# A two-layer vision tower: weight loads moved behind the first attention, and attention values as products of single heads

## The chip, the cores and the metric

The kernel runs on one core of one Trainium2 chip. The metric is the device time of one execution in microseconds, as the median of several runs. One further execution was taken with the profiler; its rows are what the prediction reads.

## The reference

Sixteen images of 96 x 96 pixels are cut into 36 patches each, so there are 576 tokens of width 256. All arithmetic is float32.

```python
h = patches @ W_proj.T + b_proj + pos_emb
h = layernorm(h + attn0(h))     # 16 heads of 16, 4 key/value heads, rope, causal; then silu(out @ W1.T) @ W2.T
h = layernorm(h + bitlinear_ffn(h))   # ternary w_fc (1024 x 256) and w_proj, plus a gated low-rank term, relu squared
h = layernorm(h + attn1(h))     # 16 heads of 16, rope, causal, then @ Wout
h = layernorm(h + moe(h))       # 8 experts, one for each token, and a shared expert
```

In both attentions a head's output is softmax(q k / 4) v over the 36 tokens of one image. In the first one, four query heads share one head of keys and values.

## The kernel before

Tokens lie along the free axis in two halves of 288. Each engine runs its own stream of instructions, written out by hand, and waits on named semaphores. The stages follow each other: embedding, first attention, first MLP (`first_up`, `down`), the ternary preparation with its transposes (`transpose_ternary`), the ternary MLP, second attention, router and shared expert, eight expert slots, and the last norm.

An attention works on sets of four images, four sets in each layer; `n` counts them, 0 to 3 in the first attention and 4 to 7 in the second (`SETS` is 4). For each set PE runs four steps. `scores(n)` (L1229) writes the scores of 16 heads by 4 images into four PSUM banks. `weights(n)` (L1241) transposes the exponentials in 16 blocks of 128 x 128, four to a PSUM bank of a ring of two banks (4 and 5); ACT copies each bank to `pT` (`weights_in`, L557). `values(n)` (L1258) multiplies them with `v17`, in which each head has 16 columns of values and a column of ones, so that the product brings the softmax's sum along, into banks 6 and 7. `heads(n)` (L1269) transposes the divided output back into the ring. DVE runs `scores_max(n)` (the maximum, L808, and two subtractions, L816), and `scores_norm(n)` (a reciprocal, L824, and one product, L827). ACT runs `softmax_exp(n)` (L549), and `heads_out(n)` (L562).

PE's order in an attention is fixed: `scores(0)`, `scores(1)`, `weights(0)`, `values(0)`, `weights(1)`, `scores(2)`, `heads(0)`, `values(1)`, `scores(3)`, `weights(2)`, `heads(1)`, `values(2)`, another stage's step, `weights(3)`, `heads(2)`, `values(3)`. In the first attention that other step is `first_chunks()`, the first four pieces of the MLP (L1353), which wait for the weights `w1` and for both subtractions of set 3. `scores(n)` waits for both subtractions of set n-1, since they share the banks.

DVE's order around them is `scores_max(2)`, `scores_norm(1)`, `ternary_scale` of `w_fc` (L747 and three small steps, first attention alone), `scores_max(3)`, `scores_norm(2)`. On ACT, `v_in_grouped(1)` (L528) copies the values of the images 8 to 15 out of PSUM, between `weights_in(0)` and `softmax_exp(1)`; `keys_in(0, 1)` (L569) follows `weights_in(1)`, and `scores(2)` waits for it.

In `values` a block of `pT` has the weights of two heads, one on partitions 0 to 35 and one on 64 to 99. `v17` holds zeros where a head's partitions meet the other head's columns:

```python
last = mm(ps[64 * q:64 * q + 64, 6 + r, h * (HD + 1):(h + 2) * (HD + 1)],
          pflat[:, at:at + 64], v17[:, q, 2 * s + r, h:h + 2, :], start=True, stop=True)
```

A set has 32 such products. A float32 product stands in the trace as two records of MATMUL and two of LDWEIGHTS, a transpose as one of each.

The loads of the weights are issued by SP in program order (L363 to L391). The large expert tile `ex` is lent to other tiles until the experts arrive: `w1` and `fc_nat` (w_fc) lie in the part that holds the patches before, so their loads, and all behind them in SP's queue, wait for the embedding (`embedded`).

Of the kernel before, what the change touches and what calls it, by code (L numbers as in the profile page):

```python
# [7 lines left out]
ALU = mybir.AluOpType  # L8
# [7 lines left out]
P = 128  # L16
# [5 lines left out]
D = 256  # L22
# [25 lines left out]
VSIZE = 2 * (IMAGES // 2) * 16 * (HD + 1)  # L48
# [14 lines left out]
def program(nc, patches, w_patch, patch_bias, pos, qkv0, w1, w2, w_fc, w_proj, u, v, fast_b, gate, qkv1, w_out,  # L63
            ln_w, ln_b, ln_w_row, ln_b_row, router, experts, shared, consts, out):
    ctx = ExitStack()
    with ctx:
# [27 lines left out]
        v17 = vflat.rearrange("p (q r h d) -> p q r h d", q=2, r=IMAGES // 2, h=16)  # L94
# [3 lines left out]
        w1_sb = under(6, 0, DC, HID)  # L98
        fc_nat = under(6, DC * HID, HC, D)
# [5 lines left out]

        fcT = sb("fcT", [P, DC, HID], F32R)
# [19 lines left out]
        pflat = late[:, 2560:2560 + 32 * SEQ + 32]  # L126
        pT = pflat[:, 0:32 * SEQ].rearrange("p (t q i) -> p t q i", t=16, q=2)
# [96 lines left out]
        v_again = sem("v_again")  # L224
# [39 lines left out]
        vb_zero = sem("vb_zero")  # L264
        v_ones = sem("v_ones")
        p_pad = sem("p_pad")
# [96 lines left out]
        def _(sp):  # L363
# [11 lines left out]
            for dst, src in ((u_sb[:], u), (v_sb[:], v), (fb_sb[:], fast_b),  # L375
                             (gate_sb[:], gate), (lnw[:], ln_w), (lnb[:], ln_b), (router_sb[:], router)):
                sp.dma_start(dst, src).then_inc(L["small"], 16)
            sp.dma_start(proj_nat, w_proj).then_inc(L["proj"], 16)
            sp.dma_start(w2_sb[:], w2).then_inc(L["w2"], 16)
            sp.wait_ge(embedded, 4)  # L380
            sp.dma_start(w1_sb, w1).then_inc(L["w1"], 16)
            sp.dma_start(fc_nat, w_fc).then_inc(L["fc"], 16)
            sp.dma_start(qkv1_sb[:], qkv1).then_inc(L["qkv1"], 16)
            sp.dma_start(wo_sb[:], w_out).then_inc(L["wo"], 16)
            sp.dma_start(sh[:], shared).then_inc(L["shared"], 16)
            for e in (0, 1, 2, 6, 7, 3, 4, 5):
# [26 lines left out]
        def _(pool):  # L413
            nc.gpsimd.memset(hT[:, :, TOK:PAD], 0.0).then_inc(pads_zero, 1)
            nc.gpsimd.memset(qT[:, :, TOK:PAD], 0.0).then_inc(pads_zero, 1)
            nc.gpsimd.memset(vflat, 0.0).then_inc(vb_zero, 1)
            nc.gpsimd.memset(soft[:, :, :, SEQ:64].rearrange("p n h j -> p (n h) j"), 0.0).then_inc(vb_zero, 1)
            nc.gpsimd.memset(mhalf, -0.5).then_inc(consts_set, 1)
            nc.gpsimd.memset(pflat[:, 32 * SEQ:], 1.0).then_inc(p_pad, 1)
            pool.wait_ge(consts_set, 1)  # L420
            pool.wait_ge(vb_zero, 2)
            pool.wait_ge(p_pad, 1)
            for hh in range(2):
                nc.gpsimd.memset(v17[64 * hh:64 * hh + 64, :, :, hh:16:2, HD:HD + 1].rearrange(
                    "p q r h d -> p (q r) h d"), 1.0).then_inc(v_ones, 1)
                pool.wait_ge(v_ones, hh + 1)
# [27 lines left out]
            pool.wait_ge(up_done, 4 * HC)  # L454
            pool.wait_ge(mid_ready, 4 * HC)
            nc.gpsimd.memset(vflat[:, 0:512], 0.0).then_inc(v_again, 1)
            pool.wait_ge(v_again, 1)
            for hh in range(2):
                nc.gpsimd.memset(v17[64 * hh:64 * hh + 64, 0, 0:2, hh:16:2, HD:HD + 1], 1.0).then_inc(v_ones, 1)
                pool.wait_ge(v_ones, hh + 3)  # L460
# [49 lines left out]
        def _(act):  # L510
# [7 lines left out]
            def v_in_grouped(H):  # L518

                if H == 0:  # L520
                    act.wait_ge(v_ones, 2)
                act.wait_ge(ring_full, ring[("v", 0, H)] + 1)
                for q in range(2):
                    for hh in range(2):
                        src = ps[64 * q:64 * q + SEQ, ring_bank("v", 0, H), 0:4 * KVW].rearrange("p (a c) -> p a c", c=HD)
                        dst = v17[64 * hh:64 * hh + SEQ, q, 4 * H:4 * H + 4, :, 0:HD].rearrange(
                            "p r (k b e) d -> p (r k) b e d", k=4, b=2)
                        last = nc.scalar.activation(dst[:, :, :, hh, :],  # L528
                                                    src.unsqueeze(2).to_broadcast([SEQ, 16, 2, HD]), ACT.Copy)
                last.then_inc(ring_free, 1)  # L530

            def v_in(s):

                if s == 0:
                    act.wait_ge(v_ones, 4)
# [1164 lines left out]
```

## Time and profile before

| what | value |
|---|---|
| median of 3 runs | 295.57 us (292.48 to 296.58) |
| the profiled execution, its own time | 294.24 us |
| its span, first to last instruction | 292.3 us |
| mean granted clock of TensorE | 0.959 |
| PE busy, share of the span | 86% |
| DVE, ACT, POOL busy | 52%, 33%, 15% |
| moved by DMA | 28.25 MB |

The profiled execution's time is its span and 1.9 us around it. It lies 0.45% below the median. A busy PE need not run at its peak: the share counts records from start to modelled end.

### The profile page before, as it was taken

What the parts mean: (1) busy time and instruction counts of PE and PEld (TensorE: products, weight loads), DVE (VectorE), ACT (ScalarE), POOL (GpSimd) and SP (SyncE); (2) the same over time, 40 slices, a digit from 0 to 9 for tenths busy, and PEclk for the clock granted to TensorE, in tenths of its full rate; (3) what the DMA queues carried; (4) which work ended last, traced back from release to release, by engine and by line L of the source; (5) the groups of instructions that cost most, each with busy time, mean ns of one, the idle gap of its engine ahead of it and who ended that gap; (6) DMA issues with size and microseconds to landing.
All of it is one profiled execution on the core that took longest, in us unless ns stands there. A gap on an engine that the chain in (4) does not pass through costs nothing.

```text
span 292.3 us, 5737 instructions
## 1 busy us (share of the span) xinstructions
PE 250.9 (86%) x2336; PEld 178.1 (61%) x2336; DVE 151.6 (52%) x328; ACT 97.1 (33%) x215; POOL 43.0 (15%) x65
## 2 busy tenths in 40 slices
PE   4999757999999777988997899789997999999850
PEld 2776646887778574985656678568772434444530
DVE  0156765856775664647498662775542211113165
ACT  1153741544202683801547362014111222332100
POOL 8000000010001152721000000220610021111202
PEclk9999997999999995999999999799899999999995
DMA  7937980000000000009600000895123001000132
GB/s 241 369 164 290 431 360 4 2 4 0 2 0 0 0 2 0 0 3 377 269 2 2 2 6 0 328 338 128 54 80 94 0 20 36 20 18 18 38 81 81
DMA packets 10345, 28.25 MB, mean 97 GB/s; under 512 B 2064, under 2 KB 7696, under 8 KB 8656
## 3 DMA queue, kind: packets, MB, share of 16 engines
q1 hardware_dynamic: 8640, 24.87, 23.6%
q0 software_dynamic: 672, 1.64, 1.7%
q10 hardware_dynamic: 1008, 1.38, 1.4%
q8 instruction: 19, 0.31, 0.5%
q14 instruction: 6, 0.05, 0.1%
HBM read 24.60 MB, written 3.28 MB: 95 GB/s over the span
## 4 chain that ended last, share of the span: by engine, by line
PE 72%; DVE 9%; issue 7%; ACT 7%; POOL 1%; DMA 1%; POOLq 0%; DVEq 0%
PE ps L1563 10%; PE ps L1326 6%; PE ps L1353 6%; PE ps L1486 5%; PE ps L1258 5%; PE ps L1182 5%; PE ps L1586 4%; PE ps L1155 4%; PE ps L1241 4%; PE ps L1493 4%; ACT late L557 2%; PE ps L1229 2%; PE ps L1210 2%; PE ps L1220 2%; PE ps L1576 2%
## 5 line engine op out<-in xcount | busy, mean ns | idle before, releaser
L1563 PE MATMUL ps<-ex,soft 128*64 x64 | 30.4, 599 | 1.3 <-ACT soft L694 1.3
L1565 PE MATMUL ps<-ex,soft 128*64 128x512 f32 x64 | 30.4, 600 | 0.0
L1112 DVE SCALAR_TENSOR_TENSOR big<-big,ps 128x512 f32<-128x512 f32 x8 | 5.5, 688 | 36.8 <-ACT big L701 36.8
L1258 PE MATMUL ps<-ex,late 128*64 128x34 f32 x512 | 17.1, 227 | 5.4 <-issue 4.9
L1258 PEld LDWEIGHTS ps<-ex,late 128*64 128x64 f32 x512 | 16.1, 140 | 6.9 <-issue 6.0
L557 ACT ACTIVATE late<-ps 128x288 f32<-128x288 f32 x32 | 13.1, 411 | 16.1 <-PE ps L1241 15.7
L1241 PE MATMUL ps<-cst,soft 128*128 128x128 f32 x128 | 17.8, 281 | 0.8 <-ACT ex L542 0.3
L1155 PE MATMUL ps<-ex 128*128 128x288 f32 x48 | 14.3, 462 | 4.3 <-DMA ex<-in_patches 4.3
L1486 PE MATMUL ps<-hT,sh 128*128 128x288 f32 x64 | 17.8, 439 | 0.0
L1353 PE MATMUL ps<-oT,ex 128*128 128x288 f32 x64 | 16.3, 411 | 0.5 <-ACT oT L562 0.5
L1241 PEld LDWEIGHTS ps<-cst,soft 128*128 128x128 f32 x128 | 13.8, 142 | 3.9 <-ACT late L557 2.4
L1563 PEld LDWEIGHTS ps<-ex,soft 128*64 128x64 f32 x64 | 8.0, 136 | 13.4 <-issue 12.5
L1586 PE MATMUL ps<-ex,oT 128*64 x64 | 15.5, 385 | 0.8 <-ACT oT L710 0.8
L1326 PE MATMUL ps<-big,w_sb 128*128 128x288 f32 x64 | 15.8, 406 | 0.0
L502 POOL DMA_INDIRECT routed<-big,yidx x8 | 7.7, 962 | 55.0 <-ACT big L719 55.0
L1588 PE MATMUL ps<-ex,oT 128*64 128x256 f32 x64 | 15.5, 385 | 0.0
L1486 PEld LDWEIGHTS ps<-hT,sh 128*128 128x128 f32 x64 | 13.0, 206 | 3.7
L1155 PEld LDWEIGHTS ps<-ex 128*128 128x128 f32 x48 | 10.3, 220 | 7.4 <-DMA ex<-in_w_patch 4.3
L808 DVE TENSOR_REDUCE small<-ps 128x32 f32<-128x1152 f32 x8 | 10.9, 1357 | 7.2 <-PE ps L1229 7.2
L1353 PEld LDWEIGHTS ps<-oT,ex 128*128 128x128 f32 x64 | 11.9, 190 | 3.9 <-ACT oT L562 0.7
L1326 PEld LDWEIGHTS ps<-big,w_sb 128*128 128x128 f32 x64 | 12.1, 190 | 3.2
L963 DVE TENSOR_TENSOR r_lo<-ex,r_hi 128x288 fp32r<-128x288 f32 x16 | 10.6, 704 | 6.5 <-POOL ex L452 6.5
(196 smaller groups left out, 507.5 us busy)
## 6 DMA issues: line engine op xcount, KB each, us to landing
ex<-in_experts SPq DMA_DIRECT2D x8, 1536.0 KB, 11.8
ex<-in_patches SPq DMA_DIRECT2D x6, 288.0 KB, 5.8
sh<-in_shared SPq DMA_DIRECT2D x1, 1536.0 KB, 12.9
slot_in<-late SPq DMA_DIRECT2D x8, 128.5 KB, 11.4
soft<-slot_in SPq DMA_DIRECT2D x8, 128.5 KB, 2.3
ex<-in_w_proj SPq DMA_DIRECT2D x1, 1024.0 KB, 6.9
w_sb<-in_w SPq DMA_DIRECT2D x1, 1024.0 KB, 8.8
ex<-in_w SPq DMA_DIRECT2D x1, 1024.0 KB, 6.2
```

The source lines that it names most:

```text
L557: nc.scalar.activation(pT[:, 4 * r:4 * r + 4, :, :], src, ACT.Copy).then_inc(ring_free, 1)
L1155: last = mm(ps[:, 4 + 2 * H + m, 0:HALF], wp_sb[:, k, m * P:(m + 1) * P], pat_sb[:, k, cols(H)], start=(k == 0), stop=(k == PC - 1))
L1182: last = mm(ps[:, raw_bank(n, i), 0:HALF], w[:, k, i * P:(i + 1) * P], hT[:, k, cols(H)], start=(k == 0), stop=(k == DC - 1))
L1241: last = tr(into[:, j * P:(j + 1) * P], soft[:, n % 2, 2 * t:2 * t + 2, :].rearrange("p a b -> p (a b)"), ident)
L1258: last = mm(ps[64 * q:64 * q + 64, 6 + r, h * (HD + 1):(h + 2) * (HD + 1)], pflat[:, at:at + 64], v17[:, q, 2 * s + r, h:h + 2, :], start= ...
L1326: last = mm(ps[:, model(n, H) + m, 0:HALF], w[:, k, m * P:(m + 1) * P], src[:, k, cols(H)], start=(k == 0), stop=(k == depth - 1))
L1353: last = mm(ps[:, i % 4, 0:HALF], w1_sb[:, k, m * P:(m + 1) * P], oT[:, k, cols(H)], start=(k == 0), stop=(k == DC - 1))
L1486: last = mm(ps[:, up_bank(i, g), 0:HALF], sh[:, at + k * INNER + m * P:at + k * INNER + (m + 1) * P], hT[:, k, cols(H)], start=(k == 0), s ...
L1563: mm(into[0:PART, :], xsT[:, s % 2, k, 0:PART], ex[:, bass.ds(expert[s] * EW + begin, INNER)], start=(k == 0), stop=(k == DC - 1))
L1565: last = mm(into[PART:SLOT, :], xsT[:, s % 2, k, PART:SLOT], ex[:, s * EW + begin:s * EW + begin + INNER], start=(k == 0), stop=(k == DC - 1))
L1586: mm(bank(6)[0:PART, 0:D], hmT[:, s % 2, k, 0:PART], ex[:, bass.ds(expert[s] * EW + begin, D)], start=(k == 0), stop=(k == IC - 1))
L1588: last = mm(bank(6)[PART:SLOT, 0:D], hmT[:, s % 2, k, PART:SLOT], ex[:, s * EW + begin:s * EW + begin + D], start=(k == 0), stop=(k == IC ...
```

## The change

Two things are changed. First, the loads. `w_fc` goes to the tile `sh` of the shared expert and `w1` to the place that `fcT` takes later; both are unused until then, and both loads are issued at the start, in the places in SP's queue where `w_proj` and `w2` were. SP then waits for `o_done`, the end of `values(3)`, and issues `w2`, `w_proj`, `qkv1`, `w_out` and the experts 0 and 1. The shared expert's load follows when the four groups of transposes of `w_fc` are done (`tern_done`), and the other experts as before.

Second, the values. Each product takes one head's weights (36 partitions, 36 columns) with one head's 17 columns, on partitions 0 to 35 or 64 to 99, and writes 36 partitions from 0 or 64 of bank 6 or 7, by the half of the partitions. A set has 64 products in place of 32. `v17` has half the columns and no zeros, and in the first attention the four heads of a group read the same columns; the memsets and waits that kept the zeros and ones are gone. The transposes take 100 of 128 partitions and columns (`ROWS`). `scores_norm` makes one product for each of the two banks, and `o_norm` counts twice.

```diff
--- before.py
+++ after.py
-VSIZE = 2 * (IMAGES // 2) * 16 * (HD + 1)
+VSIZE = 2 * (IMAGES // 2) * 8 * (HD + 1)
+ROWS = 64 + SEQ
 VAT = 2 * EW - VSIZE
...
         vflat = under(4, VAT, 1, VSIZE).rearrange("p o n -> p (o n)")
-        v17 = vflat.rearrange("p (q r h d) -> p q r h d", q=2, r=IMAGES // 2, h=16)
+        v17 = vflat.rearrange("p (q r h d) -> p q r h d", q=2, r=IMAGES // 2, h=8)
...
-        w1_sb = under(6, 0, DC, HID)
-        fc_nat = under(6, DC * HID, HC, D)
+        fc_nat = sh[:, 0:HC * D].rearrange("p (a b) -> p a b", a=HC)
...
+        w1_sb = nc.alloc_sbuf_tensor_at("w1_sb", [P, DC, HID], F32, offset=next_place())
         fcT = sb("fcT", [P, DC, HID], F32R)
         w2_sb = nc.alloc_sbuf_tensor_at("w2_sb", [P, HC, D], F32, offset=next_place())
...
-        pflat = late[:, 2560:2560 + 32 * SEQ + 32]
-        pT = pflat[:, 0:32 * SEQ].rearrange("p (t q i) -> p t q i", t=16, q=2)
+        pT = late[:, 2560:2560 + 32 * SEQ].rearrange("p (t q i) -> p t q i", t=16, q=2)
...
                              (gate_sb[:], gate), (lnw[:], ln_w), (lnb[:], ln_b), (router_sb[:], router)):
                 sp.dma_start(dst, src).then_inc(L["small"], 16)
+            sp.dma_start(fc_nat, w_fc).then_inc(L["fc"], 16)
+            sp.dma_start(w1_sb[:], w1).then_inc(L["w1"], 16)
+            sp.wait_ge(o_done, SETS)
+            sp.dma_start(w2_sb[:], w2).then_inc(L["w2"], 16)
             sp.dma_start(proj_nat, w_proj).then_inc(L["proj"], 16)
-            sp.dma_start(w2_sb[:], w2).then_inc(L["w2"], 16)
-            sp.wait_ge(embedded, 4)
-            sp.dma_start(w1_sb, w1).then_inc(L["w1"], 16)
-            sp.dma_start(fc_nat, w_fc).then_inc(L["fc"], 16)
             sp.dma_start(qkv1_sb[:], qkv1).then_inc(L["qkv1"], 16)
             sp.dma_start(wo_sb[:], w_out).then_inc(L["wo"], 16)
-            sp.dma_start(sh[:], shared).then_inc(L["shared"], 16)
-            for e in (0, 1, 2, 6, 7, 3, 4, 5):
+            for e in (0, 1, None, 2, 6, 7, 3, 4, 5):
+                if e is None:
+                    sp.wait_ge(tern_done, 4)
+                    sp.dma_start(sh[:], shared).then_inc(L["shared"], 16)
+                    continue
                 if e == 2:
                     sp.wait_ge(down_done, 8)
                 if e == 3:
...
-            nc.gpsimd.memset(vflat, 0.0).then_inc(vb_zero, 1)
-            nc.gpsimd.memset(soft[:, :, :, SEQ:64].rearrange("p n h j -> p (n h) j"), 0.0).then_inc(vb_zero, 1)
+            nc.gpsimd.memset(soft[:, :, :, SEQ:64].rearrange("p n h j -> p (n h) j"), 0.0).then_inc(soft_zero, 1)
             nc.gpsimd.memset(mhalf, -0.5).then_inc(consts_set, 1)
-            nc.gpsimd.memset(pflat[:, 32 * SEQ:], 1.0).then_inc(p_pad, 1)
+            nc.gpsimd.memset(v17[:, :, :, :, HD:HD + 1].rearrange("p q r h d -> p (q r) h d"), 1.0).then_inc(v_ones, 1)
             pool.wait_ge(consts_set, 1)
-            pool.wait_ge(vb_zero, 2)
-            pool.wait_ge(p_pad, 1)
-            for hh in range(2):
-                nc.gpsimd.memset(v17[64 * hh:64 * hh + 64, :, :, hh:16:2, HD:HD + 1].rearrange(
-                    "p q r h d -> p (q r) h d"), 1.0).then_inc(v_ones, 1)
-                pool.wait_ge(v_ones, hh + 1)
...
-            pool.wait_ge(up_done, 4 * HC)
-            pool.wait_ge(mid_ready, 4 * HC)
-            nc.gpsimd.memset(vflat[:, 0:512], 0.0).then_inc(v_again, 1)
-            pool.wait_ge(v_again, 1)
-            for hh in range(2):
-                nc.gpsimd.memset(v17[64 * hh:64 * hh + 64, 0, 0:2, hh:16:2, HD:HD + 1], 1.0).then_inc(v_ones, 1)
-                pool.wait_ge(v_ones, hh + 3)
             for n in range(2, 4):
                 rsqrt(n)
...
             def v_in_grouped(H):
...
                 for q in range(2):
                     for hh in range(2):
-                        src = ps[64 * q:64 * q + SEQ, ring_bank("v", 0, H), 0:4 * KVW].rearrange("p (a c) -> p a c", c=HD)
-                        dst = v17[64 * hh:64 * hh + SEQ, q, 4 * H:4 * H + 4, :, 0:HD].rearrange(
-                            "p r (k b e) d -> p (r k) b e d", k=4, b=2)
-                        last = nc.scalar.activation(dst[:, :, :, hh, :],
-                                                    src.unsqueeze(2).to_broadcast([SEQ, 16, 2, HD]), ACT.Copy)
+                        src = ps[64 * q:64 * q + SEQ, ring_bank("v", 0, H), 0:4 * KVW].rearrange(
+                            "p (r k d) -> p r k d", r=4, k=4)
+                        last = nc.scalar.activation(v17[64 * hh:64 * hh + SEQ, q, 4 * H:4 * H + 4, 0:4, 0:HD], src,
+                                                    ACT.Copy)

             def v_in(s):

-                if s == 0:
-                    act.wait_ge(v_ones, 4)
...
-                        dst = v17[64 * hh:64 * hh + SEQ, q, 2 * s:2 * s + 2, hh:16:2, 0:HD]
+                        dst = v17[64 * hh:64 * hh + SEQ, q, 2 * s:2 * s + 2, :, 0:HD]
...
-                    src = bank(ring_bank("p", n, r)).rearrange("p (t q i) -> p t q i", t=4, q=2)[:, :, :, 0:SEQ]
-                    nc.scalar.activation(pT[:, 4 * r:4 * r + 4, :, :], src, ACT.Copy).then_inc(ring_free, 1)
+                    src = bank(ring_bank("p", n, r))[0:ROWS].rearrange(
+                        "p (t q i) -> p t q i", t=4, q=2)[:, :, :, 0:SEQ]
+                    nc.scalar.activation(pT[0:ROWS, 4 * r:4 * r + 4, :, :], src, ACT.Copy).then_inc(ring_free, 1)
...
             def scores_norm(n):
-                o17 = ps[:, 6:8, 0:16 * (HD + 1)].rearrange("p r (h d) -> p r h d", d=HD + 1)
+                o17 = ps[0:ROWS, 6:8, 0:16 * (HD + 1)].rearrange("p b (x d) -> p b x d", d=HD + 1)
                 dve.wait_ge(o_done, n + 1)
-                link(V.reciprocal(srec.rearrange("p (r h) -> p r h", r=2).unsqueeze(3), o17[:, :, :, HD:HD + 1]))
+                link(V.reciprocal(srec[0:ROWS].rearrange("p (b x) -> p b x", b=2).unsqueeze(3), o17[:, :, :, HD:HD + 1]))
                 if n >= 2:
                     dve.wait_ge(ring_full, ring[("o", n - 2)] + 1)
-                V.tensor_tensor(osb[:, n % 2, :, :].rearrange("p r (h d) -> p r h d", d=HD), o17[:, :, :, 0:HD],
-                                srec.rearrange("p (r h) -> p r h", r=2).unsqueeze(3).to_broadcast([P, 2, 16, HD]),
-                                ALU.mult).then_inc(o_norm, 1)
+                into = osb[0:ROWS, n % 2, :, :].rearrange("p r (x b d) -> p (r x) b d", x=8, b=2)
+                for hh in range(2):
+                    V.tensor_tensor(into[:, :, hh, :], o17[:, hh, :, 0:HD],
+                                    srec[0:ROWS, 16 * hh:16 * hh + 16].unsqueeze(2).to_broadcast([ROWS, 16, HD]),
+                                    ALU.mult).then_inc(o_norm, 1)
...
-                        last = tr(into[:, j * P:(j + 1) * P],
-                                  soft[:, n % 2, 2 * t:2 * t + 2, :].rearrange("p a b -> p (a b)"), ident)
+                        last = tr(into[0:ROWS, j * P:j * P + ROWS],
+                                  soft[0:ROWS, n % 2, 2 * t:2 * t + 2, :].rearrange("p a b -> p (a b)")[:, 0:ROWS],
+                                  ident[0:ROWS, 0:ROWS])
...
             def values(n):
                 s = n % SETS
                 pe.wait_ge(ring_free, max(ring[("p", n, 3)] + 1, values_at(n)))
-                pe.wait_ge(p_pad, 1)
                 if n:
-                    pe.wait_ge(o_norm, n)
+                    pe.wait_ge(o_norm, 2 * n)
                 for r in range(2):
                     for c in range(DC):
                         for g in range(4):
                             t = 4 * g + 2 * r + c
-                            h = 8 * c + 2 * g if n >= SETS else 4 * g + 2 * c
-                            for q in range(2):
-                                at = (2 * t + q) * SEQ
-                                last = mm(ps[64 * q:64 * q + 64, 6 + r, h * (HD + 1):(h + 2) * (HD + 1)],
-                                          pflat[:, at:at + 64], v17[:, q, 2 * s + r, h:h + 2, :],
-                                          start=True, stop=True)
+                            x = 4 * c + g if n >= SETS else 2 * g + c
+                            at = (8 * r + x) * (HD + 1)
+                            for hh in range(2):
+                                rows = slice(64 * hh, 64 * hh + SEQ)
+                                for q in range(2):
+                                    last = mm(ps[64 * q:64 * q + SEQ, 6 + hh, at:at + HD + 1], pT[rows, t, q, :],
+                                              v17[rows, q, 2 * s + r, x if n >= SETS else x // 2, :],
+                                              start=True, stop=True)
                 last.then_inc(o_done, 1)
...
             def heads(n):
-                pe.wait_ge(o_norm, n + 1)
+                pe.wait_ge(o_norm, 2 * n + 2)
                 into = bank(ring_place("o", n))
                 for r in range(2):
                     for c in range(DC):
                         at = c * 2 * P + r * P
-                        last = tr(into[:, at:at + P], osb[:, n % 2, r, c * P:(c + 1) * P], ident)
+                        last = tr(into[:, at:at + ROWS], osb[0:ROWS, n % 2, r, c * P:(c + 1) * P],
+                                  ident[0:ROWS, 0:ROWS])
                 last.then_inc(ring_full, 1)
```

## Rows read from the trace of the kernel before

**Rows 1.** The page: busy time of the engines, and the chain that ended last.
```profile
PE 250.9 (86%) x2336; PEld 178.1 (61%) x2336; DVE 151.6 (52%) x328; ACT 97.1 (33%) x215; POOL 43.0 (15%) x65
...
PE 72%; DVE 9%; issue 7%; ACT 7%; POOL 1%; DMA 1%; POOLq 0%; DVEq 0%
```

**Rows 2.** The page: the DMA queue that carries instructions; packets, MB, share of 16 engines.
```profile
q8 instruction: 19, 0.31, 0.5%
```

**Rows 3.** Windows: each engine's busy us (instructions), PE clock, DMA share, GB/s.
```profile
30.00:40.00 10.00, 7.27 (x161) 6.13 (x162) 6.29 (x10) 6.94 (x14) 0.00 (x0) 1.00 1.03 431
40.00:50.00 10.00, 6.54 (x187) 5.26 (x173) 5.65 (x6) 1.76 (x3) 0.00 (x0) 0.83 0.29 118
```

**Rows 4.** Timeline of PE in the first attention; start, us, line, tiles, [idle before <-releaser].
```profile
32.05 1.54 PE L1258 MATMUL ps<-ex,late 128*64 128x34 f32 x47
35.07 0.67 PE L1258 MATMUL ps<-ex,late 128*64 128x34 f32 x17 [1.48 <-issue]
35.66 2.25 PE L1241 MATMUL ps<-cst,soft 128*128 128x128 f32 x16
39.04 0.65 PE L1220 MATMUL ps<-mask_bf 128*128 128x288 bf16 x4 [1.13 <-ACT ex L569]
39.62 0.89 PE L1229 MATMUL ps<-ex,big 32*36 32x72 f32 x64
40.44 0.66 PE L1269 MATMUL ps<-cst,late 128*128 128x128 f32 x4
41.02 0.77 PE L1258 MATMUL ps<-ex,late 128*64 128x34 f32 x19
45.25 1.80 PE L1258 MATMUL ps<-ex,late 128*64 128x34 f32 x45 [3.46 <-issue]
46.99 1.14 PE L1220 MATMUL ps<-mask_bf 128*128 128x288 bf16 x4
48.06 1.27 PE L1229 MATMUL ps<-ex,big 32*36 32x72 f32 x64
...
54.37 4.15 PE L1353 MATMUL ps<-oT,ex 128*128 128x288 f32 x16
```

**Rows 5.** Timeline of SP: the first load that waits for the embedding.
```profile
22.53 0.33 SPq L381 DMA_DIRECT2D ex<-in_w  x1
```

**Rows 6.** DMA issues: tile, engine, KB, median us from issue to landing.
```profile
w_sb<-in_w SPq DMA_DIRECT2D x1, 1024.0 KB, 8.8
```

**Rows 7.** Timeline of PE in the second attention.
```profile
165.03 0.89 PE L1229 MATMUL ps<-ex,big 32*36 32x72 f32 x64
165.85 0.66 PE L1269 MATMUL ps<-cst,late 128*128 128x128 f32 x4
166.44 2.06 PE L1258 MATMUL ps<-ex,late 128*64 128x34 f32 x64
```

**Rows 8.** Timeline of PE from the first MLP on.
```profile
63.25 4.15 PE L1353 MATMUL ps<-oT,ex 128*128 128x288 f32 x16
...
76.20 11.80 PE L1326 MATMUL ps<-big,w_sb 128*128 128x288 f32 x48
...
92.38 1.91 PE L1391 MATMUL ps<-cst,ex 128*128 128x128 f32 x16
```

**Rows 9.** Timeline of DVE in the first attention.
```profile
47.49 0.69 DVE L827 TENSOR_TENSOR late<-ps,small 128x512 f32<-128x512 f32 x1
48.10 2.27 DVE L747 TENSOR_REDUCE small<-ex 128x8 f32<-128x2048 f32 x1
...
50.89 1.36 DVE L808 TENSOR_REDUCE small<-ps 128x32 f32<-128x1152 f32 x1
52.28 1.42 DVE L816 TENSOR_TENSOR soft<-ps,small 128x576 f32<-128x576 f32 x2
```

**Rows 10.** Timeline of ACT, first attention, values copied out of PSUM.
```profile
32.28 2.47 ACT L528 ACTIVATE ex<-ps 36x512 f32<-36x512 f32 x4 [0.76 <-PE ps L1192]
```

**Rows 11.** Timeline of ACT, second attention, the same copy.
```profile
149.58 1.58 ACT L542 ACTIVATE ex<-ps 36x256 f32<-36x256 f32 x4 [0.40 <-PE ps L1210]
```

More of the change, by code:

```diff
@@ L223, in program @@
         roped = sem("roped")
-        v_again = sem("v_again")
         k_roped = sem("k_roped")
@@ L263, in program @@
         r_out = sem("r_out")
-        vb_zero = sem("vb_zero")
         v_ones = sem("v_ones")
-        p_pad = sem("p_pad")
+        soft_zero = sem("soft_zero")
         mask_ready = sem("mask_ready")
@@ L520, in v_in_grouped @@
                 if H == 0:
-                    act.wait_ge(v_ones, 2)
+                    act.wait_ge(v_ones, 1)
                 act.wait_ge(ring_full, ring[("v", 0, H)] + 1)
@@ L812, in scores_max @@
                 if n == 0:
-                    dve.wait_ge(vb_zero, 2)
+                    dve.wait_ge(soft_zero, 1)
                 for h in range(2):
```

## The prediction

> **What bounds the kernel now.** I read the chain that ended last first: PE holds 72% of it, DVE 9%, and 7% is "issue", time in which the waiting engine waited for nothing that the profile shows [rows 1]. So what shortens PE's stream, or its idle time, counts. Next I looked for large idle times of PE with "issue" as cause. In the first attention there are two, both in the middle of a run of equal products in `values`, where the program has no wait: 1.48 us in set 0, and 3.46 us in set 1 [rows 4]. Set 1 therefore takes from 41.02 to 46.99, 5.97 us; the same 64 records took 2.06 us without a gap in the second attention [rows 7].
>
> What PE lacks there is instructions. A queue that carries only instructions moved 0.31 MB in 19 packets [rows 2]. PE has 2336 matmuls and 2336 weight loads [rows 1], so if the queue is mostly PE's, a packet is 4672 / 19 = 246 instructions. Between the end of the first gap (35.07) and the start of the second (41.02 + 0.77 = 41.79) PE ran 17 + 16 + 4 + 64 + 4 + 19 = 124 matmuls and as many weight loads, 248 instructions [rows 4]: one packet. The windows show why packets were late: the DMA engines were busy at a share of 1.03, at 431 GB/s, from 30 to 40 us, and still at 0.29 from 40 to 50 us, and PE's clock was 0.83 there [rows 3]. The traffic is what SP began to issue at 22.53 us, when the embedding was done [rows 5].
>
> The Trainium skill ("Runtime: NRT & Kernel Launch", section "Instruction fetch mechanics") says that PE gets its instructions in blocks of 256 by DMA and that crossing a block is mostly hidden. The 248 between the gaps agree with the block; the 3.46 us do not agree with hidden. By that sentence alone the gaps would have another cause and the loads could move without any gain; that is rival D.
>
> **The loads.** Gone from the first attention are `w1`, `w_fc`, `qkv1`, `w_out`, the shared expert and two experts. `w1` and `w_fc` take the place of `w_proj` and `w2` at the start, byte for byte, so I cost the embedding at nothing. The terms for the first attention, from its own rows:
>
> - The first gap, 1.48 us, goes. ACT would have held part of it: its copy in `v_in_grouped(1)` ended at 32.28 + 2.47 = 34.75 [rows 10], and the exponentials for `weights(1)` are queued behind it. The copy now writes 256 elements in place of 512, which the second attention shows at 1.58 us for four [rows 11], 0.9 us less. So `scores(2)`, now at 39.04, should start near 37.55: 1.5 us.
> - The second gap: `values(1)` falls from 5.97 to about 2.05 us, 3.9 us. `scores(3)` then waits about 0.1 us for the subtractions of set 2, so 3.8 us.
> - The slow clock behind the gap goes. `scores(3)` ran from 46.99 to 49.33 (2.34 us), `scores(2)` from 39.04 to 40.51 (1.47 us) [rows 4]: 0.9 us.
> - A stall passes to DVE. Between `values(1)` and the subtractions of set 3 it has the division (about 1.25 us, below), `ternary_scale` with its small steps (48.10 to 50.89, 2.79 us), the maximum (1.36 us) and the subtractions (1.42 us) [rows 9]: 6.85 us with the steps between. PE's way is `scores(3)` 1.47, `weights(2)` about 2.3, `heads(1)` 0.6 and `values(2)` 2.05, 6.4 us. `first_chunks` waits for both, so 0.5 us is given back.
>
> That makes 1.5 + 3.8 + 0.9 - 0.5 = 5.7 us: `first_chunks`, at 54.37 now [rows 4], near 48.7.
>
> The loads come back behind `o_done` at 63.25 (old time). `w2` is wanted at 76.20, 12.95 us later [rows 8]; it landed 8.8 us after its issue with others around it [rows 6], and it is now first in its queue. `w_proj`, second, is wanted by DVE at about the same point: two loads of 1.05 MB at 431 GB/s are 5 us. The cost is nothing as long as `first_up` covers it; without the cover it is what the landing exceeds 12.95 us. PE's instructions are safe from the same traffic: from 63.25 to 92.38 it runs some 120 matmuls, about one packet in 29 us, while the slowest packet seen took at most 10.2 us (35.07 to 45.25, counted from the end of the gap before). The shared expert's load follows the transposes of `w_fc`, about 100 us before its use, and SP passes that wait long before the one in front of expert 2 (`down_done`), so nothing behind it is later.
>
> **The products.** No row shows 64-row products with 36 columns of weights and 17 moving. Before, a record in `values` cost about 2.0 / 64 = 31.3 ns (2.06 us less the tail of the last) with 64 columns of weights [rows 7]. In `scores` a record with 36 columns of weights, 72 moving, and partitions that alternate, cost (165.85 - 165.03) / 64 = 12.8 ns [rows 7]. Scaled by columns of weights the first gives 17.6 ns. There are now 128 records in a set: 1.64 us at 12.8 ns, 4.0 us at an unchanged 31.3 ns. I take 16 ns, 2.05 us, nearest to the `scores` row, since these products alternate between partition halves too. Then `values` itself gains nothing.
>
> The Trainium skill speaks against this part: "TensorEngine Tiling (Array Packing)", section "Instruction Overhead", says that a matmul carries some 60 cycles, so that one with a single moving column takes as long as one with 60. The `scores` row's 12.8 ns, for 72 columns in each of two passes, lies below 60 cycles at 2.4 GHz (25 ns), so between tiles the rule does not bind there; no row has 17 columns. At 25 ns, an estimate from that page, a set would take 3.2 us and the total would be about the time before.
>
> **The small terms.** A 128 x 128 transpose costs about 110 ns in a stream (1.91 us for 16 with a tail [rows 8]); at 100 columns I estimate 86 ns. With the ring of two banks, half of a set's 16 lie on the path: 0.2 us a set, and 0.1 us for a `heads`. In the first attention only the last set and `heads(2)`, `heads(3)` show it (0.3 us), in the second all four sets and the last `heads` (0.9 us). `scores_norm` makes two products of 256 in place of one of 512, 0.69 us [rows 9]; I estimate 0.42 us each, 0.15 us more, on the path once, at the end of the second attention; set 4's division also stands ahead of the rotation of the second half's keys on DVE, which takes another 0.2 us. Second attention: 0.9 - 0.35 = about 0.5 us. POOL loses memsets and ACT a wait, for nothing: both were done long before their readers.
>
> **Sum.** 5.7 + 0.3 + 0.5 = 6.5 us from the profiled execution's 294.24 us: 287.7 us. That execution lies 0.45% below the median of 295.57 us; on its scale 289.0 us.
>
> **The rivals.**
>
> A. The new record costs what the old one does, 31.3 ns, by the overhead of a small product. Then each set takes 4.0 us, 2.0 us more than a set without gaps. The first attention loses all it gained and about 0.5 us (gaps and clock give 6, four sets take about 6.5); the second loses 4 x 2.0 less 1.2 of small terms and slack, 6.8 us: 301.5, on the median's scale 303 us. It is slower from about 23 ns a record on. For it: 17 columns is the smallest product of the kernel. Against it: the 12.8 ns of `scores`. Halfway, at 23 to 25 ns, the two parts cancel: 296 us.
>
> C. Instructions stay the limit. `values` now holds 256 instructions in 2.05 us, a whole packet. Without traffic the fastest shown is `scores`, `heads` and `values`, 264 instructions from 165.03 to 168.50, 3.5 us, without a gap [rows 7]; so a packet may take up to that. A gap of half the difference, 0.7 us, in each of 8 sets gives back 5.6 us: 293.3, scaled 294.6 us.
>
> D. The gaps are not from the loads and stay. Then only small terms and the copy remain, about 1.2 us: 293, scaled 294.4 us. Against it: in the second attention, with no bulk loads beside it, no set has such a gap.
>
> E. The loads disturb the first MLP, `w2` landing behind the 6.3 MB of its group: 15 us at 431 GB/s and 2 us more, 4 us over the cover: 291.7, scaled 293 us. Against it: first in, first landed so far.
>
> **How the numbers follow.** The forecast has 0.58, A 0.13, the halfway case 0.09, C 0.11, D 0.05, E 0.04. The forecast's own range is 287 to 291.5 us: its low end is 12.8 ns a record (0.4 us in the five sets that are on the path), its high end a leftover gap of 2 us. From 286 to 298 us all but A and some tails are inside, so that is the range. Two per cent, 5.9 us, is about what a measurement of this kernel can tell from no change; the forecast is near it, and three quarters of its chance lie beyond. Faster: 0.75 x 0.58 and a little of E, 0.45. Slower: A, 0.13. Same: 0.42.
>
> **What would show it.** After: no gap over 0.3 us by "issue" in the first attention; the DMA share near zero from 25 us to the end of `values(3)`, and near one for some 15 us after; clock 1.0 all through the first attention; `first_chunks` near 48.7 us, held by DVE's subtractions; 128 records of a set in 1.6 to 2.3 us. A set of 3 us or more, new gaps inside `values`, or a wait for `w2` before `down` would make the prediction wrong.

## The result, and the profile after

The changed kernel takes 301.09 us (median of 4 runs, 299.9 to 301.92) against 294.61 us (292.48 to 296.58) for the kernel before: a ratio of 1.0218, 95% interval 1.0132 to 1.0305. It is slower, though the interval leaves open whether by as much as 2%; the forecast was 289.0 us and faster. Ratios leave out runs more than 1.5% above the fastest of their kernel, while medians and ranges are of all runs, because several kernels here differ from run to run by their clock, and that is part of the finding.

Four lines of the page, to be held against [rows 1, 2] and the mean clock of 0.959 before. PEclk is the granted TensorE clock in 40 equal slices, in tenths:

```profile
PE 258.8 (87%) x2848; PEld 183.4 (61%) x2848; DVE 153.2 (51%) x336; ACT 94.4 (32%) x215; POOL 38.1 (13%) x59
...
PEclk9999855768999978997999559959799999999995
...
q8 instruction: 23, 0.38, 0.5%
...
PE 79%; DVE 8%; ACT 5%; issue 4%; DMA 1%; POOL 1%; POOLq 0%; DVEq 0%
```

"Issue" fell from 7% of the chain to 4%, the way that was forecast, but the clock fell to a mean of 0.884. The instruction queue carries 4 packets more for 1024 instructions more: 256 a packet. The windows, against [rows 3], show where the clock and the loads went:

```profile
30.00:40.00 10.00, 7.37 (x249) 5.70 (x246) 6.04 (x11) 5.52 (x13) 0.00 (x0) 0.76 0.02 3
40.00:50.00 10.00, 9.92 (x271) 7.98 (x269) 9.20 (x13) 3.98 (x9) 0.00 (x0) 0.50 0.01 2
50.00:60.00 10.00, 8.85 (x128) 6.85 (x121) 6.58 (x18) 3.67 (x10) 0.00 (x0) 0.72 0.02 5
60.00:70.00 10.00, 8.56 (x147) 6.63 (x148) 2.77 (x7) 1.98 (x6) 1.31 (x3) 0.66 0.45 151
70.00:80.00 10.00, 9.50 (x42) 7.33 (x41) 5.48 (x14) 4.08 (x11) 0.00 (x0) 1.00 1.02 424
```

The last three numbers of a row are the granted clock, the DMA share and GB/s. The DMA engines are idle in the first attention (0.01 to 0.02) and full in the first MLP (1.02): the loads moved. But from 40 to 50 us TensorE ran at its lower level, 1.2 GHz, throughout, and for more than half of the 20 us after that. PE's timeline in the first attention, against [rows 4, 8]:

```profile
31.57 1.32 PE L1247 MATMUL ps<-ex,late 36*36 36x17 f32 x128
34.07 0.86 PE L1228 MATMUL ps<-cst,soft 100*100 100x100 f32 x8 [1.19 <-ACT soft L533]
35.09 1.55 PE L1228 MATMUL ps<-cst,soft 100*100 100x100 f32 x8 [0.16 <-ACT late L542]
37.77 1.12 PE L1207 MATMUL ps<-mask_bf 128*128 128x288 bf16 x4 [1.12 <-ACT ex L554]
...
40.88 2.49 PE L1247 MATMUL ps<-ex,late 36*36 36x17 f32 x128
...
49.31 2.04 PE L1247 MATMUL ps<-ex,late 36*36 36x17 f32 x121
52.28 0.32 PE L1247 MATMUL ps<-ex,late 36*36 36x17 f32 x7 [0.93 <-issue]
52.53 5.67 PE L1343 MATMUL ps<-oT,w_sb 128*128 128x288 f32 x16
...
60.65 0.90 PE L1247 MATMUL ps<-ex,late 36*36 36x17 f32 x81
62.81 0.91 PE L1247 MATMUL ps<-ex,late 36*36 36x17 f32 x47 [1.25 <-issue]
63.66 6.92 PE L1343 MATMUL ps<-oT,w_sb 128*128 128x288 f32 x16
```

Set 0's products took 1.32 us, less than any value I had allowed. Then PE waits 1.19 us for the exponentials and transposes them, and the clock falls inside the second eight transposes, which begin at 35.09 (1.55 us; the eight before took 0.86). From there the same work costs up to twice as much: `scores(2)` begins at 37.77, 1.27 us earlier than before, but set 1's products take 2.49 us, and the MLP's first pieces 5.67 and 6.92 us where they took 4.15. Two gaps by issue are left, 0.93 and 1.25 us, though SP issues no load between 9.96 and 63.78 us. The second attention repeats it: a gap of 0.51 us, and 16 transposes in 2.98 us behind it:

```profile
162.99 1.09 PE L1247 MATMUL ps<-ex,late 36*36 36x17 f32 x103 [0.50 <-ACT late L542]
164.60 0.43 PE L1247 MATMUL ps<-ex,late 36*36 36x17 f32 x25 [0.51 <-issue]
164.96 2.98 PE L1228 MATMUL ps<-cst,soft 100*100 100x100 f32 x16
```

### The profile page after: what moved, and what is told of

The parts are those of the page before. It is cut to its first block, busy times and chain, and to the rows that moved or that the text cites. A ratio compares the mean times of both kernels' runs of the same rounds, so it can differ in the third digit from the quotient of the medians.

```text
span 299.0 us, 6759 instructions
## 1 busy us (share of the span) xinstructions
PE 258.8 (87%) x2848; PEld 183.4 (61%) x2848; DVE 153.2 (51%) x336; ACT 94.4 (32%) x215; POOL 38.1 (13%) x59
## 4 chain that ended last, share of the span: by engine, by line
PE 79%; DVE 8%; ACT 5%; issue 4%; DMA 1%; POOL 1%; POOLq 0%; DVEq 0%
PE ps L1553 10%; PE ps L1343 7%; PE ps L1476 7%; PE ps L1316 6%; PE ps L1169 5%; PE ps L1228 5%; PE ps L1576 4%; PE ps L1247 4%; PE ps L1142 4%; PE ps L1483 4%; PE ps L1421 3%; PE ps L1216 2%; PE ps L1436 2%; PE ps L1207 2%; PE ps L1197 2%
## 5 line engine op out<-in xcount | busy, mean ns | idle before, releaser
L1343 PE MATMUL ps<-oT,w_sb 128*128 128x288 f32 x64 | 20.6, 489 | 0.5 <-ACT oT L547 0.5
L1228 PE MATMUL ps<-cst,soft 100*100 100x100 f32 x128 | 18.4, 302 | 2.2 <-ACT soft L533 1.2
L1476 PE MATMUL ps<-hT,sh 128*128 128x288 f32 x64 | 20.2, 482 | 0.0
L1343 PEld LDWEIGHTS ps<-oT,w_sb 128*128 128x128 f32 x64 | 14.7, 234 | 5.4 <-ACT oT L547 0.7
L1228 PEld LDWEIGHTS ps<-cst,soft 100*100 100x100 f32 x128 | 14.5, 156 | 5.4 <-ACT late L542 2.4
L1476 PEld LDWEIGHTS ps<-hT,sh 128*128 128x128 f32 x64 | 14.5, 232 | 4.3
L542 ACT ACTIVATE late<-ps 100x288 f32<-100x288 f32 x32 | 12.7, 410 | 14.2 <-PE ps L1228 13.8
L1247 PE MATMUL ps<-ex,late 36*36 36x17 f32 x1024 | 14.2, 199 | 3.3 <-issue 2.7
L793 DVE TENSOR_REDUCE small<-ps 128x32 f32<-128x1152 f32 x8 | 10.9, 1357 | 11.0 <-PE ps L1216 11.0
L1247 PEld LDWEIGHTS ps<-ex,late 36*36 36x36 f32 x1024 | 13.0, 135 | 5.1 <-issue 3.9
L950 DVE TENSOR_TENSOR r_lo<-ex,r_hi 128x288 fp32r<-128x288 f32 x16 | 11.3, 753 | 5.9 <-POOL ex L446 5.9
```

The source lines that it names most:

```text
L542: nc.scalar.activation(pT[0:ROWS, 4 * r:4 * r + 4, :, :], src, ACT.Copy).then_inc(ring_free, 1)
L1228: last = tr(into[0:ROWS, j * P:j * P + ROWS], soft[0:ROWS, n % 2, 2 * t:2 * t + 2, :].rearrange("p a b -> p (a b)")[:, 0:ROWS], ident[0:RO ...
L1247: last = mm(ps[64 * q:64 * q + SEQ, 6 + hh, at:at + HD + 1], pT[rows, t, q, :], v17[rows, q, 2 * s + r, x if n >= SETS else x // 2, :], st ...
L1343: last = mm(ps[:, i % 4, 0:HALF], w1_sb[:, k, m * P:(m + 1) * P], oT[:, k, cols(H)], start=(k == 0), stop=(k == DC - 1))
L1476: last = mm(ps[:, up_bank(i, g), 0:HALF], sh[:, at + k * INNER + m * P:at + k * INNER + (m + 1) * P], hT[:, k, cols(H)], start=(k == 0), s ...
```

## The experiments

Two theories at first. The clock theory: the loads pay, and the new products leave TensorE at its lower level, where the rest of the stage runs slowly. The load theory: the first MLP pays for the loads. Later a third question came up, whether instructions that come late limit the products as well (rival C).

The DMA records of the traces answer one part of it at once. Each gap by issue of 0.5 us or more inside `values` or `scores`, in every trace kept here, ends 1.2 to 1.6 us after one packet of 16 KB on the instruction queue has landed. In the kernel before, packets landed at 33.69 and 43.86 us, and PE went on at 35.07 and 45.25; in the changed kernel they landed at 50.93 and 61.24, and PE went on at 52.28 and 62.81. So these gaps are waits for instructions, with the bulk loads running and without them.

### One part at a time

The loads alone (`loads_only`) are the kernel before with these edits; `values_only` is the changed kernel with them reversed.

```diff
-        w1_sb = under(6, 0, DC, HID)
-        fc_nat = under(6, DC * HID, HC, D)
+        fc_nat = sh[:, 0:HC * D].rearrange("p (a b) -> p a b", a=HC)
...
+        w1_sb = nc.alloc_sbuf_tensor_at("w1_sb", [P, DC, HID], F32, offset=next_place())
...
-            sp.wait_ge(embedded, 4)
+            sp.dma_start(fc_nat, w_fc).then_inc(L["fc"], 16)
+            sp.dma_start(w1_sb[:], w1).then_inc(L["w1"], 16)
+            sp.wait_ge(o_done, SETS)
```

> The kernel before with the moved loads alone (old products). Clock theory (the change loses because the new products leave TensorE at its lower clock level): the two gaps of 1.48 and 3.46 us in the first attention go, the mean clock stays at 0.96 or rises, and the time is 288 to 291 us, against 294.6 before. Load theory (the moved loads cost the first MLP what the change lost): 297 us or more, with waits or slow work between 60 and 80 us.

> The changed kernel with the old places and order of the loads (new products alone). Clock theory: long stretches at the lower clock level in both attentions, mean clock 0.90 or less, gaps by issue in the first attention as before, 301 to 307 us. Load theory: near the time of before, 293 to 296 us.

The loads alone: 291.63 us (289.67 to 293.58) against 296.87 us for before on that chip, ratio 0.9861 (0.9773 to 0.995), clock of the profiled run 0.972. The products alone: 302.13 us (299.38 to 305.04), ratio 1.0141 (1.0051 to 1.0231), clock 0.89. PE in the first attention, with the loads alone:

```profile
32.17 2.04 PE L1261 MATMUL ps<-ex,late 128*64 128x34 f32 x64
35.73 2.23 PE L1244 MATMUL ps<-cst,soft 128*128 128x128 f32 x16 [1.52 <-ACT soft L552]
39.08 0.65 PE L1223 MATMUL ps<-mask_bf 128*128 128x288 bf16 x4 [1.12 <-ACT ex L572]
...
41.06 2.06 PE L1261 MATMUL ps<-ex,late 128*64 128x34 f32 x64
...
50.06 4.12 PE L1356 MATMUL ps<-oT,w_sb 128*128 128x288 f32 x16 [0.17 <-DVE soft L819]
...
71.86 11.80 PE L1329 MATMUL ps<-big,w_sb 128*128 128x288 f32 x48
```

Both gaps by issue are gone, and `first_chunks` is held by DVE's subtractions, as the prediction had it. The MLP begins its second product (71.86) without a wait for `w2`. Its own windows have the clock at 1.00 from 30 to 80 us:

```profile
40.00:50.00 10.00, 9.34 (x271) 7.82 (x251) 9.19 (x13) 4.54 (x10) 0.00 (x0) 1.00 0.01 3
...
60.00:70.00 10.00, 9.50 (x42) 7.33 (x41) 6.14 (x16) 4.11 (x10) 0.43 (x1) 1.00 0.98 398
```

PE's waits before `weights(1)` and `scores(2)`, 1.52 and 1.12 us, are no shorter here than in the changed kernel (1.19 and 1.12), and the clock holds. So the waits alone don't bring it down. The load theory fell with these two runs: the loads gain, the products lose, each by an interval that excludes no change. The parts do not add, though: beside the new products the moved loads show no gain (ratio 1.0141 without them, 1.0218 and, in a later series, 1.0127 with them). When each step starts, in the profiled runs:

| start of, us | before | loads alone | changed |
|---|---|---|---|
| `scores(2)` | 39.04 | 39.08 | 37.77 |
| `first_chunks` | 54.37 | 50.06 | 52.53 |
| the MLP's next pieces | 63.25 | 58.91 | 63.66 |
| `down` of the first MLP | 76.20 | 71.86 | 79.28 |
| `scores(4)`, second attention | 149.83 | 146.82 | 154.23 |
| `values(7)` | 180.80 | 177.79 | 186.52 |
| end of the span | 292.3 | 288.1 | 299.0 |

### The transposes

```diff
-                        last = tr(into[0:ROWS, j * P:j * P + ROWS],
-                                  soft[0:ROWS, n % 2, 2 * t:2 * t + 2, :].rearrange("p a b -> p (a b)")[:, 0:ROWS],
-                                  ident[0:ROWS, 0:ROWS])
+                        last = tr(into[:, j * P:(j + 1) * P],
+                                  soft[:, n % 2, 2 * t:2 * t + 2, :].rearrange("p a b -> p (a b)"), ident)
```

> The changed kernel with the transposes of the exponentials at 128 x 128 as before. If the products alone let the clock fall: mean clock still 0.88 to 0.90 and 300 to 303 us. If the smaller transposes do: mean clock 0.95 or more and 290 to 295 us.

Neither: four runs from 290.77 us at a clock of 0.954 to 303.57 us at 0.902. Three of the four runs (0.912, 0.934, 0.954) have a higher clock than any of the changed kernel's ten (0.878 to 0.909), so the size of the transposes seems to have a part in it; four runs do not show how large. The profiled run kept the upper level from 30 to 40 us, and had 0.83 and 0.66 in the windows after; no ratio is given.

### Work in the waits

```diff
+            def fill(count, into):
+                for _ in range(count):
+                    mm(ps[:, into, 0:P + SEQ], mask_bf[:, 0:P], mask_bf[:, :], start=True, stop=True)
...
                 values(n0)
+                pe.wait_ge(s_sub, 2 * n0 + 4)
+                fill((16, 0)[layer], 0)
                 weights(n0 + 1)
+                fill((14, 16)[layer], 0)
...
                 values(n0 + 1)
+                fill((12, 12)[layer], ring_place("p", n0 + 2, 0))
                 scores(n0 + 3)
```

and three more such places.

> The changed kernel with extra products whose result is thrown away: 128 x 128 weights by 164 columns in bf16, put on PE where it waits in the attentions (before weights(1), scores(2), scores(3) and first_chunks in the first; before scores(5), values(4), scores(6) and scores(7) in the second), 50 in the first and 48 in the second. Clock theory: the clock is back at 0.95 or more and the time 288 to 294 us. If the clock is only a symptom and not what costs: 300 us or more, as the extra work adds to PE.

292.88 us (289.56 to 296.15), ratio 0.9876 (0.9815 to 0.9936); five of six runs have a clock of 0.945 to 0.951. PE does 98 products more than the changed kernel, and the kernel is faster than before. So the clock is what costs. The profiled run is the sixth, the slowest (296.15 us, clock 0.929). It holds the upper level through the stretch where the changed kernel had 0.76 and 0.50, but runs at the lower one in the second attention:

```profile
30.00:40.00 10.00, 9.40 (x291) 7.97 (x289) 7.38 (x13) 6.21 (x15) 0.00 (x0) 1.00 0.02 5
40.00:50.00 10.00, 7.24 (x310) 5.84 (x307) 9.01 (x13) 4.55 (x10) 0.00 (x0) 1.00 0.02 3
...
170.00:180.00 10.00, 10.00 (x162) 7.94 (x158) 4.35 (x7) 3.19 (x7) 0.00 (x0) 0.50 0.02 4
```

What else is left shows in PE's timeline of that run, from gap to gap:

```profile
41.82 0.87 PE L1247 MATMUL ps<-ex,late 36*36 36x17 f32 x74 [1.03 <-issue]
42.62 1.02 PE L1264 MATMUL ps<-mask_bf 128*128 128x164 bf16 x12
43.48 0.65 PE L1207 MATMUL ps<-mask_bf 128*128 128x288 bf16 x4
44.06 0.67 PE L1216 MATMUL ps<-ex,big 32*36 32x72 f32 x38
45.56 0.47 PE L1216 MATMUL ps<-ex,big 32*36 32x72 f32 x26 [0.82 <-issue]
...
50.51 0.62 PE L1247 MATMUL ps<-ex,late 36*36 36x17 f32 x49 [1.02 <-issue]
```

Between the first two gaps there are 74 + 12 + 4 + 38 = 128 matmuls, with as many weight loads: exactly 256 instructions, with no bulk load running. In all, the waits by issue inside `values` and `scores` come to 4.7 us (3.4 and 1.3) in that run.

The same places with transposes, occupied for about the same time:

```diff
-                for _ in range(count):
-                    mm(ps[:, into, 0:P + SEQ], mask_bf[:, 0:P], mask_bf[:, :], start=True, stop=True)
+                for _ in range((2 * count + 2) // 3):
+                    tr(ps[:, into, 0:P], ident, ident)
```

> The filled kernel with its extra products replaced by extra transposes (128 x 128, float32, two for three products, about the same time), at the same places. If PE only has to be occupied in its waits: clock 0.92 or more and 290 to 297 us, as with the extra products. If the kind of work counts: clock 0.91 or less and 299 us or more.

Ten runs from 287.24 to 296.44 us (median 294.25), all with a clock of 0.945 to 0.955. The median is level with before on that chip (293.96 us); the ratio of 0.982 (0.9747 to 0.9894) rests on two of the ten, 287.24 and 289.74 us. Transposes in the waits hold the mean clock as well as products do. They did not hold the time as well in most runs: the profiled one (294.96 us) has 5.9 us of gaps by issue inside `values`.

### Wider products

Each product streams 34 columns of `v17`; the second 17 are overwritten by the product after it. For that the heads go in ascending order in the first attention too, and `v17` is set to zero once at the start.

```diff
-                                    last = mm(ps[64 * q:64 * q + SEQ, 6 + hh, at:at + HD + 1], pT[rows, t, q, :],
-                                              v17[rows, q, 2 * s + r, x if n >= SETS else x // 2, :],
-                                              start=True, stop=True)
...
+                                wide = (HD + 1) if r and x == 7 else 2 * (HD + 1)
+                                last = mm(ps[64 * q:64 * q + SEQ, 6 + hh, at:at + wide], pT[rows, t, q, :],
+                                          ex[rows, 4 * EW + flat:4 * EW + flat + wide], start=True, stop=True)
```

> The changed kernel in which each product of a single head streams 34 columns in place of 17 (the second 17 are overwritten by the next product; the zeros are set once more at the start). Same number of instructions. If the few columns of a product are what lets the clock fall: mean clock 0.94 or more, 292 to 296 us. If it is the small share of the array (36 rows by 36 columns) or the waits: clock 0.88 to 0.91 and 299 to 303 us.

290.17 us (289.1 to 298.53): three of five runs at a clock of 0.942 or 0.943 and 289 to 290 us, the others at 0.893 and 0.912 and 298.53 and 295.2 us. The ratio of 0.9833 (0.9754 to 0.9912) is that of the three. A set costs the same, 1.33 us for 128 records at the upper level. The lines are from the run at 0.912:

```profile
32.24 1.33 PE L1252 MATMUL ps<-ex,late 36*36 36x34 f32 x128
...
40.91 2.49 PE L1252 MATMUL ps<-ex,late 36*36 36x34 f32 x128
...
51.96 0.26 PE L1252 MATMUL ps<-ex,late 36*36 36x17 f32 x7 [1.99 <-issue]
52.14 4.15 PE L1347 MATMUL ps<-oT,w_sb 128*128 128x288 f32 x16
...
60.63 0.91 PE L1252 MATMUL ps<-ex,late 36*36 36x34 f32 x47 [0.96 <-issue]
```

The clock still falls behind set 0, but it is back before `first_chunks`. Since the runs differed, I took this kernel, the changed one and the loads alone once more, on one chip.

> The changed kernel once more, beside the others on one chip. If the fall of the clock belongs to its products and not to one chip or the moment: mean clock 0.88 to 0.91 in every run and 299 to 303 us. If it comes and goes by chance: some runs at 0.94 and 290 us.

> The kernel with 34 columns streamed in each product of a single head, once more beside the changed one. If the columns count: most runs at a mean clock of 0.94 and 289 to 291 us, at least 8 us below the changed kernel on the same chip. If the first look was chance: as many low runs as the changed kernel has.

> The moved loads alone once more, on the same chip as the changed kernel. If the loads are the part that pays: 1.5 to 2.5% below before in each comparison, 8 us or more below the changed kernel. If the first comparison was lucky: within 1% of before.

| | median us (range) | ratio to before (interval) | clock of the runs |
|---|---|---|---|
| changed, 6 runs | 299.58 (296.76 to 303.3) | 1.0127 (1.006 to 1.0193) | 0.878 to 0.909 |
| wide, 12 runs | 293.34 (289.41 to 295.83) | 0.995 (0.9902 to 0.9998) | 0.903 to 0.943 |
| loads alone, 6 runs | 290.27 (288.81 to 293.35) | 0.9881 (0.9818 to 0.9945) | 0.946 to 0.972 |

The changed kernel never came above 0.91, in either series. The wide one does better, but not as I expected of most runs: only 3 of 12 were at 0.936 or more, and it lies 6.2 us below the changed kernel, not 8. Against before it is about level (0.995). So twice the columns gained 6.2 us here, at no cost in the products themselves; the order of the heads changed with them and was not tried alone.

### Half of the products

The filled kernel with 32 products in a set, each of one head's weights with the columns of two heads; what it computes is not the reference.

```diff
-                    for c in range(DC):
-                        for g in range(4):
+                    for x in range(0, 8, 2):
...
+                                          v17[rows, q, 2 * s + r, h:h + 2, :].rearrange("p h d -> p (h d)"),
```

> The filled kernel with half of the products: 32 in a set, each with the weights of one head by the 34 columns of two heads (the odd heads are computed with their neighbour's weights, so this part is not the reference's). Half the instructions in values, 128 in place of 256. If the gaps inside values are late instructions (a block of 256 takes some 3.7 us to come): no gap by issue over 0.3 us in the attentions, against 4.7 us in the filled kernel, and 284 to 288 us. If they come from the form of the products: gaps remain, and 288 us or more.

282.81 us (280.98 to 283.73), ratio 0.9592 (0.9519 to 0.9665), and no gap by issue in either attention. Set 1 and what follows it:

```profile
39.46 0.78 PE L1250 MATMUL ps<-ex,late 36*36 36x34 f32 x64
40.18 1.02 PE L1267 MATMUL ps<-mask_bf 128*128 128x164 bf16 x12
41.95 0.66 PE L1210 MATMUL ps<-mask_bf 128*128 128x288 bf16 x4 [0.75 <-DVE soft L804]
```

The wide kernel's products have the same form (36 rows, 36 by 34 columns), 128 records in a set in place of 64, and it has gaps of 1.99 and 0.96 us; the rate is nearly the same, 12 ns a record against 10.4. So the gaps came from the number of instructions and not from the form. The two filled kernels ran on two chips; each against before on its own, the halved one lies about 8.4 us lower (0.9876 less 0.9592, of 295 us). The 4.7 us of gaps and 8 sets x 0.5 us of products, 4 us, account for about that.

### Work in the wait of the ternary MLP

```diff
                 if H:
+                    pe.wait_ge(relu_ready, HC - 3)
+                    for _ in range(30):
+                        mm(ps[:, 0, 0:P + SEQ], mask_bf[:, 0:P], mask_bf[:, :], start=True, stop=True)
                     pe.wait_ge(relu_ready, HC)
```

> The moved loads alone, and 30 extra bf16 products (128 x 128 by 164 columns, result thrown away) where PE waits for the first half's activations in the ternary MLP; there the clock fell to half after 2.1 us of idle time. If the clock follows what PE does before, it stays at its upper level from 106 to 116 us, mean clock 0.98 or more, and the time is 287 to 290 us, 2 to 4 us below the moved loads alone. If that fall has another cause: 291 to 293 us.

288.19 us (287.49 to 292.43), ratio 0.9807 (0.9743 to 0.9871). The interval overlaps both of the loads alone, so a gain from the filling is not shown. The clock did not do as expected either. Windows of 5 us, the loads alone:

```profile
105.00:110.00 5.00, 3.29 (x10) 1.58 (x10) 3.63 (x7) 2.40 (x6) 1.52 (x3) 0.83 0.00 0
110.00:115.00 5.00, 4.78 (x20) 4.70 (x20) 1.46 (x4) 3.30 (x7) 2.01 (x3) 0.50 0.00 0
```

and with the filling:

```profile
95.00:100.00 5.00, 4.02 (x16) 2.76 (x14) 2.17 (x5) 1.75 (x4) 0.52 (x1) 0.70 0.04 13
...
105.00:110.00 5.00, 4.47 (x38) 2.88 (x35) 3.24 (x6) 2.65 (x7) 2.14 (x3) 1.00 0.00 0
110.00:115.00 5.00, 4.29 (x21) 4.29 (x22) 1.54 (x4) 3.11 (x7) 2.00 (x3) 0.66 0.00 0
```

The upper level holds over the filled wait, but the clock now falls in a new place before it (95 to 100 us, 0.70, where the loads alone had 1.00), and it still falls behind it (0.66 in place of 0.50). The mean clock is 0.973, against 0.972 without the filling. Of the versions that compute the reference, the loads alone, this one and the changed kernel with products in its waits are clear of both kernels.

## Why the prediction was wrong

- What PE lacked, and the term for the loads: right. The gaps by issue went with the loads, and the packets that landed just before each gap's end show that it was instructions. `first_chunks` moved from 54.37 to 50.06 with the loads alone, 4.3 us; I had 5.7, of which 0.9 belong to the shorter copy, which this kernel lacks. The copy was rightly named: with the loads alone ACT takes the place of the first gap (1.52 us), and in the changed kernel `scores(2)` starts at 37.77, near the forecast's 37.55.
- The loads in the first MLP cost nothing, as forecast; rivals D and E are out.
- The cost of a record: too high at the upper clock. I took 16 ns within 12.8 to 31.3; it is 1.32 us / 128 = 10.3 ns. Rival A, and the halfway case with it, failed as mechanisms, though their times (303 and 296 us) lay nearer to the result. The Trainium skill ("TensorEngine Tiling (Array Packing)", "Instruction Overhead") gives a matmul some 60 cycles of overhead, by my estimate 25 ns at 2.4 GHz, and the same latency for one column as for 60. The second half agrees with the traces: 128 records take 1.32 us with 17 columns and 1.33 us with 34. The first does not bind these records, at 10.3 ns each.
- The step that failed: "The slow clock behind the gap goes", and the whole sum behind it, which costed every step at rows of the upper level. I took the low clock of the first attention for a result of the gap alone. With the old products that holds (the loads alone have 1.00 from 30 to 80 us). With the new ones it does not: the changed kernel runs about two thirds of its time from 30 to 70 us at the lower level (0.76, 0.50, 0.72, 0.66: a mean of 0.66, and 2 x (1 - 0.66) = 0.68) without a long gap before. "Clock 1.0 all through the first attention" was the observation that would show it, and it failed, as did `first_chunks` near 48.7 us (52.53) and "no gap over 0.3 us". Its price by the table: against the loads alone the changed kernel is 1.3 us ahead at `scores(2)` and 7.4 us behind at `down`, 2.2 us of that in two gaps by issue. At the end of the span it is 10.9 us behind; the second attention and the router's stage add the rest (clock 0.74 from 160 to 170 us, 0.57 from 170 to 180 and 0.78 from 190 to 200, where the loads alone have 1.00).
- No rival named the clock. Filling the waits with products brings it back and takes the kernel from 1.3 or 2.2% above before to 1.2% below, filling them with transposes to about the time before; so for the loss the clock is shown to be the cause. What exactly the products do to it is not settled: their columns have a part (wide), the size of the transposes seems to (128 x 128), and PE's occupation in its waits has the largest (filled, both kinds). With the old products the same waits do no harm.
- Rival C was partly true. The gaps inside `values` are shown to come with the number of instructions. But it is not a fixed time for a block, as I priced it: in the changed kernel 124 matmuls lie between the gaps that end at 52.28 and 62.81, one block in 10.5 us, and there still was a gap of 1.25 us at its end. The packet that ended it began to move only at 59.99 us, with the DMA engines idle. Why so late, no run shows; a block's last part, consumed at 10 ns a record, seems to be what runs dry, which is an inference from where the gaps stand.

## What to carry to other kernels

Cost a step at both levels of the clock if the change makes PE's work lighter or its waits larger; a shorter run of products is no gain if the stage around it drops to half speed. When a change has two parts, price each part as a kernel of its own: here one gains 1.2 to 1.4%, the other loses 1.4%, and together they lose 1.3 to 2.2%. Counting instructions between unexplained gaps tells whether PE waits for its own program, and then fewer instructions (filled_half), or transfers moved elsewhere (the loads alone), helped here.

## What the runs showed of the hardware

- Small products in four tiles of the array (36 rows by 36 columns, from partitions 0 and 64) go at 10.3 to 10.4 ns a record with their weight loads, 17 or 34 columns moving; at the lower clock 2.49 us / 128 = 19.5 ns.
- The clock is not the same in all runs of one kernel. The loads alone had 289.67 and 289.87 us at 0.972, and 293.4 and 293.58 us at 0.951: 1.3% of time goes with the clock.
- Work whose result is thrown away can pay: 98 extra products took 7 us or more off the changed kernel's time (ratio to before 0.9876, against 1.0127 and 1.0218).
- Blocks of 256 instructions come late in two ways: up to 3.46 us behind bulk loads [rows 4], and about 0.5 to 2 us with idle DMA engines in runs of products at 10 to 13 ns a record. Either way PE goes on 1.2 to 1.6 us after the block's packet has landed.
